# A DLRM tower on one core: two pairs of chunks split a slot earlier, masked copies of x0 by DMAs, and a reordered start

### What is the reference?

```python
def _L0_rec_ref(inputs, f0, f1, f2):      # inputs (512, 39, 16), f0 (39*39, 128), f1 and f2 (128*39, 128)
    x0 = inputs
    xk = inputs
    outs = []
    for W in (f0, f1, f2):
        b, f, d = x0.shape
        g = xk.shape[1]
        z = jnp.einsum('bfd,bgd->bfgd', x0, xk).reshape(b, f * g, d)
        cur = jnp.einsum('bpd,pm->bmd', z, W)
        outs.append(cur)
        xk = cur
    return jnp.sum(jnp.concatenate(outs, axis=1), axis=-1)

e = jnp.stack([tbl_0[ids[:, 0]], ..., tbl_38[ids[:, 38]]], axis=1)
z = _L0_rec_ref(e, L0_rec_f0, L0_rec_f1, L0_rec_f2)
h = jnp.concatenate([z, dense_ctx], axis=1)
h = jnp.maximum(h @ W_top1 + b_top1, 0.0)
h = jnp.maximum(h @ W_top2 + b_top2, 0.0)
y = h @ W_top3
```

### What was edited?

Six things are done. The masked copies of a chunk (`diag_sb`, now for all four tiles of two chunks, zeroed once) are written by eight DMAs on SyncE's queue ahead of the fifth group of shifts, and no longer by GpSimd. GpSimd only gathers, in one loop without paces, and the second gather no longer waits for chunk 0's x0. The splits of pairs 4 and 6 move to the slot before, at halves 10, 12, 14 and 16. All three pieces of W1 are turned and rounded ahead of x0's first turn, the second piece in banks of its own. Filler matmuls (9, 1, 2 and 3 of them) stand around the first turn and the first x1. Chunk 1's turn and rows move from the end of the start into slot 0, whose z0 steps then lie later, and the first group of a slot waits for x1's low part only at its third matmul.

```diff
-X1_AT = tuple(h + 1 for h in Z0_AT)
+FIRST_TURN_AT, FIRST_A_AT = 0, 2
+FIRST_Z0_AT = (6, 8, 10, 11, 13, 14, 15)
+WARM_UPS = (9, 1, 2, 3)
...
-FIRST_SPLIT_AT = (11, 12, 13, 14)
-X0_TURN_AT = (15, 17)
+FIRST_SPLIT_AT = (12, 13, 14, 15)
+EARLY_PAIRS, EARLY_SPLIT_AT = (4, 6), (10, 12, 14, 16)
+X0_TURN_AT, FIRST_X0_TURN_AT = (15, 17), (16, 18)
...
+def split_step(t, k, h):
+    pair = 2 * t + (k + 2) // 2
+    at = FIRST_SPLIT_AT if pair == 1 else SPLIT_AT
+    if k % 2 == 1 and pair + 1 in EARLY_PAIRS:
+        pair, at = pair + 1, EARLY_SPLIT_AT
+    elif k % 2 == 1 or pair in EARLY_PAIRS:
+        return None, None
+    return (pair, at.index(h)) if 1 <= pair < PAIRS and h in at else (None, None)
...
-        diag_sb = sb("diag_sb", [128, 2, SB, F0 + 1])
+        diag_sb = sb("diag_sb", [128, 2, SUBS, SB, F0 + 1])
...
-        w1_banks = v_ps + a_ps
+        w1_banks = [v_ps + a_ps, [pair_ps, x1_ps, turn_ps, s_ps], v_ps + a_ps]
... SyncE (the third piece of W1 is also loaded ahead of w0)
+            def diag(t, k):
+                c = 4 * t + k
+                sp.wait_ge(x0c_ready, c + 1)
+                if c >= 2:
+                    sp.wait_ge(s_done, SUBS * (c - 1))
+                for b in range(SB):
+                    sp.dma_start(diag_sb[b:128:SB, c % 2, :, b, :],
+                                 x0c[b:128:SB, c % 4, :, :]).then_inc(diag_in[c % 2], 16)
...
                 for q, rows in enumerate(T0_ROWS):
...
+                    if q == SHIFT_BUFS:
+                        diag(t, k)
... GpSimd
-                if n == 1:
-                    pool.wait_ge(x0t_ready, 1)
...
-            slots(pool, slot)
+            for pair in range(1, PAIRS):
+                if pair > 1:
+                    pool.wait_ge(e_split, pair - 1)
+                nc.gpsimd.tensor_tensor(ids_now[:, :, :], ids_sb[:, pair:pair + 1, :],
+                                        table_rows_sb[:, :, :], ALU.add).then_inc(ids_moved, 1)
+                pool.wait_ge(ids_moved, pair)
+                for i in range(FH):
...
                     pool.indirect_dma_start(
... VectorE
+            nc.vector.memset(diag_sb[:, :, :, :, :], 0.0).then_inc(diag_zeros, 1)
             low_w1(0)
+            low_w1(1)
+            low_w1(2)
             dve.wait_ge(pads_ready, 4)
             split_first(0)
...
-                low_w1(1)
                 dve.wait_ge(w0_ready, 1)
...
                 split_first(1)
-                low_w1(2)
... TensorE
+            def warm_up(n):
+                for _ in range(n):
+                    nc.tensor.matmul(x1_ps[:, :], sel_sb[:, ON_IDB:ON_IDB + 128], sel_sb[:, 0:COLS], start=True, stop=True)
-            turn_w1(0)
-            turn_w1(1)
+            for p in range(len(W1_PIECES)):
+                turn_w1(p)
             pe.wait_ge(consts_in, 32)
+            pe.wait_ge(w1_lo_ready, 8)
+            warm_up(WARM_UPS[0])
             turn_first(0)
+            warm_up(WARM_UPS[1])
...
                 nc.tensor.matmul(to, high, w_low, start=False, stop=False)
+                if low_ready:
+                    pe.wait_ge(x1_lo_ready, low_ready)
                 return nc.tensor.matmul(to, low, w_high, start=False, stop=True)
...
-                    if k == -1 and h == HALVES - 2:
-                        turn_first(1)
...
-                            pe.wait_ge(x1_lo_ready, 4 * t + k + 1)
+                            pe.wait_ge(x1_hi_ready, 4 * t + k + 1)
...
+                    if 4 * t + k == 0 and h == FIRST_TURN_AT:
+                        turn_first(1)
+                    if 4 * t + k == 0 and h == FIRST_A_AT:
+                        pe.wait_ge(x0t_ready, 2)
+                        rows_of_x0(1)
...
-                        pe.wait_ge(diag_ready, before + 1)
+                        if s == 0:
+                            pe.wait_ge(diag_in[(k - 1) % 2], 16 * SB * ((4 * t + k - 1) // 2 + 1))
... first_pairs of TensorE
+                warm_up(WARM_UPS[2])
                 pe.wait_ge(a_ready, 1)
                 for i in range(2):
                     select(i)
+                warm_up(WARM_UPS[3])
                 pe.wait_ge(w0_ready, 1)
...
                     if i == T0 - 2:
-                        turn_w1(2)
+                        columns_of_x0(0)
```

More of the change, by code:

```diff
@@ L87, with z0_at, x0_turn_at @@
 SEL_COLS = IDB + 128
+ON_3 = SEL_F
+ON_IDB = ON_3 + IDB - SEL_3
+ON_COLS = ON_3 + SEL_COLS - SEL_3
+def z0_at(t, k):
+    return FIRST_Z0_AT if 4 * t + k == 0 else Z0_AT
+def x0_turn_at(t, k):
+    return FIRST_X0_TURN_AT if 4 * t + k == 0 else X0_TURN_AT
+def split_step(t, k, h):
[6 more added lines that the diff above has]
+    return (pair, at.index(h)) if 1 <= pair < PAIRS and h in at else (None, None)
 def s_at(k):
@@ L240, in dlrm_tower @@
         x2t_ready = sem("x2t_ready")
-        diag_ready = sem("diag_ready")
+        diag_zeros = sem("diag_zeros")
+        diag_in = [sem("diag_in0"), sem("diag_in1")]
         s_done = sem("s_done")
@@ L327, in _ @@
             sp.dma_start(dense_sb[0:D, :], dense_t).then_inc(late_in, 16)
+            sp.wait_ge(pads_ready, 4)
+            sp.wait_ge(diag_zeros, 1)
+            def diag(t, k):
[6 more added lines that the diff above has]
+                                 x0c[b:128:SB, c % 4, :, :]).then_inc(diag_in[c % 2], 16)
             def slot(t, k):
-                if k < 0 or not exists(t, k + 1):
+                if k < 0 or not exists(t, k):
+                    return
+                if not exists(t, k + 1):
+                    diag(t, k)
                     return
@@ L506, in slot @@
                         nc.scalar.activation(x1_hi[:, (k + 1) % 2, :], x1_ps[:, :], ACT.Copy).then_inc(x1_hi_ready, 1)
-                    if k % 2 == 0 and k > -2 and h - 1 in X0_TURN_AT and exists(t, k + 2):
-                        part = X0_TURN_AT.index(h - 1)
+                    if k % 2 == 0 and k > -2 and h - 1 in x0_turn_at(t, k) and exists(t, k + 2):
+                        part = x0_turn_at(t, k).index(h - 1)
                         act.wait_ge(turned, 4 * t + k + 2 + part + 1)
@@ L516, in slot @@
                         last.then_inc(x0t_ready, 1)
-                    if h == HALVES - 1 and k == -1:
+                    if 4 * t + k == 0 and h == FIRST_TURN_AT + 1:
                         turn_out(1)
-                    if h == HALVES - 1 and exists(t, k + 2):
-                        act.wait_ge(a_done, 4 * t + k + 3)
-                        nc.scalar.activation(a_sb[:, :], pair_ps[0:3 * F0, :], ACT.Copy).then_inc(a_ready, 1)
+                    if 4 * t + k == 0 and h == FIRST_A_AT + 1:
+                        rows_out(2)
+                    if h == HALVES - 1 and k != -1 and exists(t, k + 2):
+                        rows_out(4 * t + k + 3)
                     if step == OUT2_AT[-1] + 1:
@@ L555, in slot @@
                         scale(t, k, s, a_ps[n % 2], A_FIELDS[i], i + 1 if i == GROUPS - 1 else i)
-            slots(act, slot, lambda: round_w1(2))
+            slots(act, slot)
         @block.vector
@@ L647, in slot @@
                     before = (k, s - 1) if s > 0 else (k - 1, SUBS - 1)
-                    if h in Z0_AT and k != -1 and exists(t, k + 1):
-                        q = Z0_AT.index(h)
+                    if h in z0_at(t, k) and k != -1 and exists(t, k + 1):
+                        q = z0_at(t, k).index(h)
                         rows = T0_ROWS[q]
@@ L698, in slot @@
                             axis=AX.X, op=ALU.add).then_inc(sum0_done, 1)
-                    split_at = FIRST_SPLIT_AT if isinstance(t, int) and t == 0 and k == 0 else SPLIT_AT
-                    if k % 2 == 0 and k > -2 and h in split_at and exists(t, k + 2):
-                        split_pair(2 * t + (k + 2) // 2, split_at.index(h))
+                    pair, step = split_step(t, k, h)
+                    if pair is not None:
+                        split_pair(pair, step)
             def first_pairs():
-                low_w1(1)
                 dve.wait_ge(w0_ready, 1)
@@ L730, in turn_first @@
                                               e_parts[rows, d, XQ * n:XQ * (n + 1)],
-                                              sel_sb[rows, IDB + XQ * q:IDB + XQ * (q + 1)], start=True, stop=True)
+                                              sel_sb[rows, ON_IDB + XQ * q:ON_IDB + XQ * (q + 1)], start=True, stop=True)
                 mm.then_inc(turned, 1)
@@ L743, in turn_w1 @@
                     for r in range(4):
-                        if p > 0 and n == 0:
-                            pe.wait_ge(w1_lo_ready, 4 * (p - 1) + r + 1)
+                        if p == 2 and n == 0:
+                            pe.wait_ge(w1_lo_ready, r + 1)
                         j, rows = (r + n) % GG, slice(32 * r, 32 * r + 32)
-                        mm = nc.tensor.matmul(w1_banks[r][32 * j:32 * j + 32, 0:(hi - lo) * MAPS]
+                        mm = nc.tensor.matmul(w1_banks[p][r][32 * j:32 * j + 32, 0:(hi - lo) * MAPS]
```

(42 more changed lines are left out.)

32 lines of the change are left out of this document (16 added, 16 removed).

### What does the profiler show before the change?

How to read it: one execution, slowest core, us unless ns; L and a number is a source line. 1 busy time by engine, 2 the same in 40 slices (tenths; PEclk the granted TensorE clock), 3 DMA queues, 4 the chain that set the end, 5 groups by cost and what they waited for, 6 DMA issues and landing times.

```text
span 704.3 us, 11656 instructions
## 1 busy us (share of the span) xinstructions
PE 673.9 (96%) x3569; PEld 489.3 (69%) x3569; DVE 616.7 (88%) x1412; ACT 498.5 (71%) x1663; POOL 254.7 (36%) x247
## 2 busy tenths in 40 slices
PE   3787999999999999999999999999999999999998
PEld 0365677667777887767777778666776787777777
DVE  1579899999999877999999887899999887899991
ACT  3156678778786657878786657778787666787882
POOL 5674817148512707126710713406831000111020
PEclk9799999999999999999999999999999999999999
DMA  7630121203020210202111020110302020030000
GB/s 227 229 80 23 36 62 22 74 3 96 4 82 11 51 47 4 82 12 63 39 49 42 15 84 4 48 46 22 78 11 83 1 66 28 0 92 1 1 1 2
DMA packets 23411, 33.85 MB, mean 48 GB/s; under 512 B 7815, under 2 KB 10615, under 8 KB 22966
## 3 DMA queue, kind: packets, MB, share of 16 engines
q1 hardware_dynamic: 18230, 31.84, 14.7%
q0 software_dynamic: 5120, 1.29, 2.0%
HBM read 9.13 MB, written 0.00 MB: 13 GB/s over the span
## 4 chain that ended last, share of the span: by engine, by line
PE 60%; DVE 19%; issue 8%; ACT 3%; DMA 0%; SPq 0%; DVEq 0%
DVE sums L684 9%; PE x_ps L921 9%; PE v_ps L777 8%; PE v_ps L779 6%; PE v_ps L778 6%; PE a_ps L777 6%; PE a_ps L779 6%; PE a_ps L778 6%; PE s_ps L891 4%; PE s_ps L980 3%; ACT scaled L451 2%; DVE scaled L627 2%; DVE sums L673 1%; DVE scaled L617 1%; DVE z_sb L657 1%
## 5 line engine op out<-in xcount | busy, mean ns | idle before, releaser
L451 ACT ACTIVATE scaled<-a_ps,x0c 128x128 f32<-128x128 f32 x1216 | 350.3, 379 | 132.6 <-PE a_ps L779 125.7
L684 DVE SCALAR_TENSOR_TENSOR sums<-v_ps,x0c,sums 128x128 f32<-128x128 f32 x768 | 214.9, 340 | 33.3 <-PE v_ps L779 33.2
L777 PE MATMUL v_ps<-w_hi,x_hi 128*128 128x512 f32 x320 | 175.9, 550 | 8.5 <-DVE e_parts L573 4.5
L393 POOL DMA_INDIRECT e_sb<-in_tables,ids_now x140 | 165.5, 1182 | 41.1 <-issue 39.2
L409 POOL TENSOR_TENSOR diag_sb<-x0c,eye_sb 128x320 f32<-128x320 f32 x64 | 61.1, 955 | 316.4 <-PE s_ps L980 316.1
L779 PE MATMUL v_ps<-w_hi,x_lo 128*128 128x512 f32 x320 | 127.0, 397 | 0.0
L778 PE MATMUL v_ps<-w_lo,x_hi 128*128 128x512 f32 x320 | 126.5, 395 | 0.0
L777 PE MATMUL a_ps<-w_hi,x_hi 128*128 128x512 f32 (+1 forms) x320 | 124.2, 388 | 0.0
L779 PE MATMUL a_ps<-w_hi,x_lo 128*128 128x512 f32 (+1 forms) x320 | 123.1, 385 | 0.0
L778 PE MATMUL a_ps<-w_lo,x_hi 128*128 128x512 f32 (+1 forms) x320 | 123.1, 385 | 0.0
L921 PE MATMUL x_ps<-z_sb,w_sb 117*128 117x512 f32 (+1 forms) x210 | 108.0, 595 | 0.5 <-DVE z_sb L657 0.5
(11 more groups left out here) (112 smaller groups left out, 635.7 us busy)
## 6 DMA issues: line engine op xcount, KB each, us to landing
b_sb<-a_sb SPq DMA_DIRECT2D x300, 78.0 KB
w_sb<-in_w SPq DMA_DIRECT2D x1, 2496.0 KB
e_sb<-in_tables,ids_now POOLq DMA_INDIRECT x140, 2.6
s_sb<-in_w SPq DMA_DIRECT2D x2, 1024.0 KB, 5.1
wt_sb<-in_wt SPq DMA_DIRECT2D x1, 768.0 KB
s_sb<-in_w SPq DMA_DIRECT2D x1, 512.0 KB, 9.9
wt_sb<-in_wt SPq DMA_DIRECT2D x1, 512.0 KB
w_raw<-in_w0a SPq DMA_DIRECT2D x1, 409.5 KB
```

The lines of the kernel that those rows point to most:

```text
L393: pool.indirect_dma_start(out=e_sb[0:rows, i, :], out_offset=None, in_=tables, in_offset=bass.IndirectOffsetOnAxis(ap=ids_now[0:rows, 0, i ...
L451: last = nc.scalar.activation(scaled[:, s % 2, to, j, :], bank[:, j * MAPS:(j + 1) * MAPS], ACT.Copy, scale=x0c[:, k % 4, s, lo + j:lo + j ...
L684: nc.vector.scalar_tensor_tensor(out=sums[:, s % 2, j, :], in0=v_ps[n % 2][:, j * MAPS:(j + 1) * MAPS], scalar=x0c[:, k % 4, s, lo + j:lo ...
L777: nc.tensor.matmul(to, high, w_high, start=True, stop=False)
```

### What were the times without the change?

| | before |
|---|---|
| time, median of 3 runs | 708.94 us (708.28 to 708.96) |
| the profiled execution's own time | 706.03 us |
| its span in the profile | 704.3 us |
| PE busy | 673.9 us (96%) |
| VectorE (DVE) busy | 616.7 us (88%) |
| ScalarE (ACT) busy | 498.5 us (71%) |
| GpSimd (POOL) busy | 254.7 us (36%) |
| granted TensorE clock, mean of the span | 0.988 |
| share of the chain that ended last | PE 60%, DVE 19%, issue 8%, ACT 3% |

### What did the forecast say?

Behind the start, PE was taken to bound the kernel, with DVE almost as full and leading in slots with splits. Start 5.7, slot 0 2.5 and early splits 3 sum to 11.2 us gained: 697.7 us, range 692.5 to 702.5.

### Faster or slower?

Run time went down by 1.6%.

| | before | after |
|---|---|---|
| time, median | 708.61 us (707.78 to 708.96, 4 runs) | 697.29 us (695.03 to 698.73, 4 runs) |
| ratio, 95% interval | | 0.9839 (0.9810 to 0.9868) |
| the profiled execution's own time | 706.03 us | 698.73 us |
| its span | 704.3 us | 696.9 us |
| granted clock, mean | 0.988 | 0.995 |

The time fell by 11.3 us; the forecast was 11.2. Timed again in another group, the changed kernel took 696.08 us beside 708.06 (ratio 0.9828, 0.9809 to 0.9847). Times are medians of all runs; the ratios leave out two slow executions at a lower mean granted clock, which fell in one group only (946.24 us at 0.66 for a variant, 748.47 us at 0.86 for the kernel before). The profile tells where the time went, and that is not where it was forecast.

The account below looks back on a forecast made before the run.

Parts of the forecast that it names:

- GpSimd's masked copies were not waited for, and moving them gains nothing: Masked copies of x0 on GpSimd: nobody waits for them, so moving them off that engine was counted as no gain.
- The start was to gain 5.7 us: Start: unheld second gather's data at about 30.0 us, slot 0 beginning near 32.5 instead of 38.22; 5.7 us gained.
- Filler matmuls were to keep the clock up: Start: first x1 steps at 1.92 us, later ones 1.02; fillers keep the clock up and give back about 2 us.
- Slot 0 was to gain 2.5 us: Slot 0: DVE idled 1.42 us for paced gathers, slow matmuls behind; sooner gathers give 3 us, less 0.5 for the turn.
- the first two terms: The start, 5.7 us gained, and slot 0, 2.5 us gained.
- The early splits of pairs 4 and 6 were to free two slots: Splits leave two DVE-bound slots for slots where PE does dense layers and DVE has room; 1.5 us each, 3 us.
- The strongest case against the gain: SyncE's queue: eight more DMAs a chunk delay z0 some 2 us in 15 slots, 30 us lost, 728 us; slower 0.06.

### Why was the prediction right, and what in it was wrong?

The total was right: 11.2 us forecast, 11.3 measured. That it came so near is luck: the prediction put the start and slot 0 at twice what they gave and the masked copies at nothing, and the two errors cancelled.

The gain has three causes of like size, by what each part measured. The masked copies of x0 off GpSimd: alone in the kernel before they gave 703.64 us beside 707.59, 4.0 us by the medians and 4.5 by the ratio of 0.9937. The new start and slot 0: with the old start and all else of the change the kernel took 700.42 us beside 696.08, 4.3 us. The early splits of pairs 4 and 6: 2.9 us by the lengths of the two slots they left, and 2.5 to 4.2 us by the times, according to the runs compared. They add up to 11 to 12, within what the times can tell.

"GpSimd's masked copies were not waited for, and moving them gains nothing": the first half was right and the conclusion wrong. No engine lost time in waiting for their result, and the list of waits was read for nothing else. But while a copy ran on GpSimd, a VectorE operation with two operands in SBUF took 1.17 us where it takes 0.68, and in slots where VectorE sets the pace such meetings moved the end (two of them, 0.98 us longer in all, stand in each of three slots that are 0.6 to 0.7 us shorter without them). In the kernel before 19 operations were longer in this way, by 8.9 us in all, and none in the changed one. It was to be seen in the trace before: the longest time of a 0.68 us operation stood at 1.23 us, though its median was 0.68. Shown by taking away, by adding and by kind: with the copies alone off GpSimd no operation was longer; 70 operations on GpSimd that read SBUF and that nobody waits for made the changed kernel 712.88 us, and 70 that only write left it at 697.12 us.

The start was to gain 5.7 us: the rows of chunk 1 at about 30.0 us and slot 0 from near 32.5. The gathers were indeed issued 4.4 us sooner, but the rows came at 33.27 us, not 30.0. The term took the landing to follow the last issue by the old distance; that distance, 1.3 us, was measured with the DMA engines 0.09 busy, and in the changed kernel the weights, 2.5 MB in the largest piece, kept them 0.98 busy at that time. With the weights held back until these rows had landed, they came at 31.26. The first group of slot 0 does begin at 32.94 us, 38.22 before, but only because its first two matmuls no longer wait for x1's low part (with that wait put back it begins at 35.26). That part, which gates the rest, starts 2.8 us sooner than before (34.58, not 37.39), half of the term.

Filler matmuls were to keep the clock up and give back about 2 us. In one profiled execution they kept it at 1.00 (1.02 us a step; 1.91 and 1.27 us for the first two without them), in the other it was 0.79 and 0.87 in the two stretches around the first steps. They give back nothing that can be measured (696.36 us without any), since VectorE waits for chunk 1's rows longer than x1 takes.

Slot 0 was to gain 2.5 us, since its split would no longer wait for a gather. It doesn't, but between two executions of the same changed kernel slot 0 took 44.67 and 40.60 us, 42.72 before; in the longer one the granted clock was 0.73 and 0.66 in two stretches in which the shorter one had 1.00. Slot 1 gives up 0.7 us in each execution of the changed kernel (38.14 us, 37.43 before); PE there waits 1.4 us for ScalarE's copy of the second half of pair 1's turn, which lies one half later. So the first two terms together were 8.2 us by forecast and 4.3 by measurement.

The early splits of pairs 4 and 6 were to free two slots bound by VectorE of 1.5 us each: right in mechanism and size. With the copies off GpSimd in both cases, each of the two slots went from 39.06 to 37.6 us, and the slots that took the splits stayed at 46.7, since VectorE had room while PE did the dense layers.

The strongest case against the gain was that eight more DMAs a chunk hold up the products z0 by some 2 us in each of 15 slots, a figure for which the prediction shows no working. They did so in slot 0 alone, by 1.73 and 0.91 us in the two executions: there VectorE waits for the shifts that stand behind the copies on SyncE's queue. An issue took 0.595 us, not 1.865, and moving all of them behind the shifts changed nothing that the times can tell (695.64 us).

What stays open: why the clock falls in slot 0 of some executions and not of others (in one place after like waits of PE), and whether the version with the weights loaded behind slot 0's shifts (694.23 us beside 696.08, overlapping intervals) is faster.

### What carries over to other kernels?

An engine that nobody waits for can still cost time by running: look at the longest duration of each group of operations on the busy engine, not only at who waits for whom, and when the longest is nearly twice the median, look for what ran on the other engines at that moment. A time from the issue of a DMA to its landing holds only for the traffic it was measured in; when an issue is moved, ask what will be in flight then. When several waits lie one behind the other, price only the one that ends last: shortening an inner one (the x1 steps here) shows in its own rows and not in the time.

### What was not expected of the hardware?

VectorE operations of 0.68 us with two operands in SBUF stretched to 1.17 us when a GpSimd operation of 0.73 us that reads SBUF had begun just ahead of them. GpSimd's side was longer at times too (its copies took 0.72 us at least and 1.78 at most in the kernel before, the memsets 0.38 to 0.40). VectorE operations that read one operand from PSUM were never longer than 0.36 us (usually 0.34) and 0.69 us (usually 0.68) in any of these runs, and 70 memsets on GpSimd stretched none. And two executions of one kernel differed by 4 us in one slot, most of it where the granted clock was 0.73 and 0.66 in the one and 1.00 in the other.
